# Moving one of sixteen row blocks of a turn from TensorE's one-hot fetch to POOL's gathers in a graph network kernel

## The chip, the cores and the metric

The kernel runs on one core of a Trainium2 chip. The metric is the device time of one execution in microseconds (us). A core has five engines with a queue each: TensorE (PE; its weight loads are counted apart as PEld), VectorE (DVE), ScalarE (ACT), GpSimd (POOL) and SyncE (SP, which only starts transfers), and 16 DMA engines. Matmul results go to PSUM, everything else on the chip lies in SBUF, and tables live in HBM.

## The reference

A graph has 6,250 nodes with 64 channels and 200,000 edges sorted by their target `dst`. First come three attention layers (GATv2, 4 heads of 16 channels), then one layer that sums over the edges, then batch normalisation and two small matrices. Cut to what matters:

```python
xl = (x @ Wl).reshape(N, H, O)
xr = (x @ Wr).reshape(N, H, O)
s = jax.nn.leaky_relu(xl[src] + xr[dst], NEG_SLOPE)
e = jnp.einsum('eho,ho->eh', s, a)
ex = jnp.exp(e - segment_max(e, dst)[dst])
alpha = ex / (segment_sum(ex, dst)[dst] + 1e-16)
out = segment_sum(xl[src] * alpha[:, :, None], dst) + b
...
msg = jax.nn.relu(x[src] + edge_attr @ W_edge.T + b_edge)
h = x + segment_sum(msg, dst)
```

What costs is `xl[src]` (and `x[src]`): 200,000 random rows of a table, in each of the four layers.

## The kernel before, in words

**Tiling.** The edges are padded to 128 x 1568: each of the 128 partitions holds a run of J = 1568 consecutive edges. A turn handles G = 16 edges of every partition, so a layer has TURNS = 98 turns, written as PAIRS = 49 loop passes of two turns, with k = 0 and 1 for the two halves of double buffers. For a turn the rows `xl[src]` are needed as 16 blocks of 128 rows (68 numbers each: 64 channels and 4 precomputed parts of the scores). They are put in `sb_xl`, one half for each k.

**Two ways to fetch a block.** The constant SHARES says how many blocks TensorE fetches, in two shares: `((0, 2), (2, 4))`, blocks 0 and 1 in the first share and 2 and 3 in the second. GE is their number (4), GD = G - GE the number left to POOL (12).

- POOL (`turn_gathers`, the recorded line is `gather`, L460) issues one indirect DMA for each of its GD blocks: 128 rows of 272 bytes from the table in HBM. Before the first of a turn it waits until the rows of the turn two before, in the same half, have been used (`s_used[k]`), and for the indices. Nothing else is in POOL's queue within a layer. Ahead of a layer's gathers it scatters 49 blocks of marks (L464), behind them it gathers the node rows.
- TensorE (`pe_gather`, L548) multiplies a one-hot matrix `sb_hot` by the table, which it keeps in SBUF in two parts (`sb_xl_parts`): for each block 7 groups x 2 parts = 14 matmuls of 128 x 476 into one PSUM bank of `pG`. Each result holds 7 candidate rows, and VectorE picks the right one in three steps (`select_stage`, L1038, copies with a mask `sb_pick_turn`, on all blocks of a share at once: 3, 2 and 1 rows of 68). ScalarE copies the row to `sb_xl` (`rows_copied`).

**The one-hot matrices.** They are built in layer 0 by VectorE (`build_one_hot`, L1030: seven comparisons of a turn's GE * 128 codes), stored as bf16 to HBM by SP (`hots`), and loaded again in the later layers. ScalarE widens them from bf16 to `sb_hot`, one share at a time (`widen`, recorded as `sb_hot<-sb_wide`); the second share of a turn in `widen_second`, in the middle of the turn, the first in `widen_first`, at its end.

**The order in an attention turn.** VectorE: the addition (`sb_s`, L1098), which waits for both shares' copied rows, for the spread `xr` and for all of POOL's gathers; the scores (L1100 to L1108); then, interleaved by hand, the three selections of the next turn's first share, the weighted rows `sb_v_g` (L1129, which frees the half of `sb_xl` for POOL), `begin_xr` (L1069), in layer 0 the comparisons, the scan of `xr` (L1077), and the three selections of the second share between three pieces of the scan of sums (L1080). ScalarE, after the sums: it hands out the turn (`sb_turn_out`), starts its store, widens the first share, copies the carry and the mask `sb_pick_turn`, and goes on to the weights. TensorE fetches two turns ahead; a share waits for its one-hot part and for the copy of the share's rows before.

**In the edge-sum layer** (`linear_turn`) POOL may refill a half after the addition (L1263) alone. VectorE selects both shares in a row behind ScalarE's mask, which stands behind the widening of both shares; TensorE adds four matmuls a turn for the edge features (L602).

The change touches the constant SHARES (L45), and through it GE and GD (L46, L47), the sizes EC and HOT, and all the functions named above. Many of ScalarE's operations are recorded under the one line of the helper `copy` (L639).

```python
for q in range(len(SHARES)):
    dve.wait_ge(s_rows[q], turn_all + 1)
dve.wait_ge(s_xl[k], (use + 1) * (16 * GD))
tt(s[:], xl[:, k, :, 0:C], xr.rearrange("p c g -> p g c"), ALU.add).then_inc(s_added, 1)
```

Of the kernel before, what the change touches and what calls it, by code (L numbers as in the profile page):

```python
# [41 lines left out]
J = 1568  # L42
TURNS = J // G
PAIRS = TURNS // 2
SHARES = ((0, 2), (2, 4))  # L45
GE = SHARES[-1][1]  # L46
GD = G - GE  # L47
EP = P * J
# [24 lines left out]
def build(nc, t):  # L73
    with ExitStack() as ctx:
# [455 lines left out]
        def _(pe):  # L530
# [7 lines left out]
            def pe_gather(copied, q, k):  # L538
# [3 lines left out]
                if q:  # L542
                    pe.wait_ge(s_pg[q - 1], copied + 1)
                    pe.sem_inc(s_passed, 1)
                for a in range(*SHARES[q]):
                    for m in range(GB):
# [6 lines left out]
            def attention_layer(l):  # L553
# [16 lines left out]
                with pe.Fori(0, PAIRS) as i:  # L570
                    for k in range(2):
                        for q in range(len(SHARES)):
                            pe.wait_ge(s_wide[q], l * TURNS + 2 * i + (k + 1))
# [18 lines left out]
            with pe.Fori(0, PAIRS) as i:  # L592
                for k in range(2):
                    for q in range(len(SHARES)):
                        pe.wait_ge(s_wide[q], 2 * i + (LAYERS * TURNS + k + 1))
# [41 lines left out]
        def _(act):  # L637
            def copy(out, in_):
                return act.activation(out, in_, ACT.Copy)  # L639
# [13 lines left out]
            def rows_copied(selected, used, q, k):  # L653

                act.wait_ge(s_sel[q], selected)
                act.wait_ge(s_used[k], used)
                lo, hi = SHARES[q]
                copy(xl[:, k, GD + lo:GD + hi, :], pG[:, lo:hi, 0:TW]).then_inc(s_rows[q], 1)
# [17 lines left out]
            def widen(ready, filled, used, k, q):  # L676
# [4 lines left out]
                act.sem_inc(s_passed, 1)  # L681
                lo, hi = SHARES[q]
                copy(hot[k][:, :, lo * P:hi * P], staged[k][:, :, lo * P:hi * P]).then_inc(s_wide[q], 1)
# [684 lines left out]
```

## Time and profile before

| what | value |
|---|---|
| time, median of 3 runs | 6963.43 us (6963.22 to 6965.17) |
| the profiled execution | 6963.48 us, its span 6960.7 us |
| busy, share of the span | TensorE 79%, weight loads 64%, VectorE 72%, ScalarE 68%, POOL 70% |
| TensorE's mean granted clock | 0.916 of full speed |
| DMA | 1018.62 MB, 146 GB/s over the span |
| most frequent groups | matmul L548 x21952, gather L460 to `sb_xl` x4704, selection L1038 x2352 |
| issues | one-hot rows loaded x294 and stored x98, 896 KB each |

How to read the rows of the next section: times are us from the span's start. A row of the timeline has the start, the length, the engine, the line and operation, output and input with their shapes, the number of instructions merged in it, and in brackets the idle time of the engine just before it with what ended it ("issue" is time in which the engine waited for nothing that the profile shows). A row of the waits has the total in us, how often, and the longest. A row of the stretches has start and end, length, then for PE, PEld, DVE, ACT and POOL the busy us and in brackets the instructions, then the granted TensorE clock, the DMA engines' busy share and GB/s.

### The profile page before, as it was taken

Reading aid. Unit: us, or ns where it says so; the run is one execution under the profiler, and the core shown is the slowest. Engines: PE = TensorE matmul, PEld = TensorE weight load, DVE = VectorE, ACT = ScalarE, POOL = GpSimd, SP = SyncE. Lnnn points to the kernel's source line nnn. Section 1 sums busy time; section 2 is a strip of 40 time slices with the busy share of each in tenths; the row PEclk is TensorE's granted clock in tenths of the full one; section 3 lists DMA queues with packets and bytes.
Section 4 is the critical chain, followed back from the end, with each engine's and each line's share of the span. In section 5 each row is a group of like instructions: output and inputs, shape, how many; then the busy total and the mean of one; then the engine's idle time right before and its main releaser. Section 6 shows DMA issues by size and latency. Waiting matters only on the chain.

```text
span 6960.7 us, 90896 instructions
## 1 busy us (share of the span) xinstructions
PE 5523.2 (79%) x22976; PEld 4472.0 (64%) x22976; DVE 5041.0 (72%) x7664; ACT 4700.1 (68%) x6139; POOL 4838.8 (70%) x5111
## 2 busy tenths in 40 slices
PE   0587887788847888888865888888883999999995
PEld 0466666666635777777754777777762777777773
DVE  6588888888856988888864998888884343434342
ACT  0477777777736888888853888888881555555553
POOL 2666666666667777777767777777775777777774
PEclk9999899999968999999976999999996999999996
DMA  8355555555524555555543555555552444444441
GB/s 351 109 148 149 149 149 149 149 149 149 149 86 134 166 166 160 165 165 164 166 116 102 166 166 163 165 166 160 166 156 55 131 134 136 129 136 128 136 128 45
DMA packets 419825, 1018.62 MB, mean 146 GB/s; under 512 B 162514, under 2 KB 195268, under 8 KB 415446
## 3 DMA queue, kind: packets, MB, share of 16 engines
q1 hardware_dynamic: 194242, 560.85, 24.8%
q0 software_dynamic: 164208, 181.25, 15.9%
q10 hardware_dynamic: 61348, 276.27, 9.8%
q14 instruction: 23, 0.19, 0.0%
q8 instruction: 4, 0.07, 0.0%
HBM read 633.43 MB, written 384.49 MB: 146 GB/s over the span
## 4 chain that ended last, share of the span: by engine, by line
POOL 30%; issue 28%; DVE 19%; ACT 17%; ACTq 2%; DMA 2%; PE 2%; DVEq 1%; POOLq 0%; SPq 0%
POOL sb_xl L460 25%; ACT sb_turn_out L639 7%; DVE pG L1038 7%; DVE sb_s_run L1080 5%; POOL sb_hot_f L460 3%; ACT pB L639 3%; ACT sb_hot L639 3%; ACT sb_v_in L639 2%; POOL marks L464 2%; DVE sb_wide L1030 2%; DVE sb_s L1263 2%; PE pG L548 1%; DVE pB L1077 1%; DVE sb_XR L984 1%; ACT L639 1%
## 5 line engine op out<-in xcount | busy, mean ns | idle before, releaser
L548 PE MATMUL pG<-sb_xl_parts,sb_hot 128*128 128x476 f32 x21952 | 5187.9, 395 | 1033.2 <-ACT sb_xl L639 684.8
L460 POOL DMA_INDIRECT sb_xl<-xl_table,sb_idx x4704 | 4443.9, 945 | 1717.6 <-issue 1439.0
L548 PEld LDWEIGHTS pG<-sb_xl_parts,sb_hot 128*128 128x128 f32 x21952 | 4273.6, 198 | 1987.6 <-issue 1356.9
L1038 DVE COPY_PREDICATED pG<-sb_pick_turn,pG 128x408 f32<-128x408 int32 (+2 forms) x2352 | 1019.1, 435 | 1083.0 <-ACT sb_pick_turn L639 963.4
L639 ACT ACTIVATE sb_hot<-sb_wide 128x1792 fp32r<-128x1792 bf16 x784 | 1320.3, 1697 | 308.0 <-ACT sb_turn_out L639 284.1
L1080 DVE TENSOR_TENSOR_SCAN sb_s_run<-pB,sb_v_in 128x272 f32<-128x272 f32 (+2 forms) x1075 | 1084.5, 1017 | 24.4 <-ACT sb_turn_out L639 4.0
L639 ACT ACTIVATE sb_turn_out<-sb_s_run 128x1088 f32<-128x1088 f32 (+1 forms) x392 | 835.2, 2131 | 2.6 <-DVE sb_s_run L1080 2.6
L639 ACT ACTIVATE sb_xl<-pG 128x136 f32<-128x136 f32 (+2 forms) x826 | 243.2, 297 | 820.7 <-DVE pG L1038 735.7
L1077 DVE TENSOR_TENSOR_SCAN pB<-sb_same_c,pB 128x1024 f32<-128x1024 f32 x294 | 672.1, 2286 | 0.1
L639 ACT ACTIVATE sb_v_in<-sb_v_g 128x1024 f32<-128x1024 f32 x291 | 595.2, 2045 | 0.0
L639 ACT ACTIVATE pB<-sb_mark 128x960 f32<-128x960 f32 x294 | 551.3, 1875 | 10.2 <-DMA sb_mark<-marks 1.2
L1098 DVE TENSOR_TENSOR sb_s<-sb_xl,pB 128x1024 f32<-128x1024 f32 x294 | 357.8, 1217 | 134.9 <-DMA sb_xl<-xl_table,sb_idx 133.2
L639 ACT ACTIVATE sb_same_c<-sb_same 128x960 f32 (+1 forms) x294 | 306.3, 1042 | 211.5 <-DVE sb_xr_carry L1162 109.3
L1102 DVE TENSOR_REDUCE sb_e_in<-sb_lr 128x64 f32<-128x1024 f32 x294 | 359.1, 1221 | 10.0
L1100 DVE SCALAR_TENSOR_TENSOR sb_lr<-sb_s,pB 128x1024 f32<-128x1024 f32 x294 | 358.9, 1221 | 10.1
L1129 DVE TENSOR_TENSOR sb_v_g<-sb_xl,pB 128x1024 f32<-128x1024 f32 x291 | 355.1, 1220 | 10.0
L1030 DVE TENSOR_SCALAR sb_wide<-sb_wide,sb_code_no 128x512 bf16<-128x512 int16 x686 | 218.9, 388 | 8.5 <-DMA sb_wide<-codes 3.1
L841 ACT ACTIVATE sb_v_in<-sb_s 128x1024 f32<-128x1024 f32 x98 | 199.4, 2035 | 14.6 <-DVE sb_s L1263 1.4
L559 PE MATMUL pG<-sb_ident,sb_h 128*64 128x128 f32 x147 | 35.3, 417 | 215.6 <-DVE sb_h L906 140.5
L639 ACT ACTIVATE pB<-sb_same 128x544 f32 (+1 forms) x98 | 62.5, 638 | 211.3 <-DVE sb_s_run L1080 211.3
L464 POOL DMA_INDIRECT marks<-sb_XR,sb_first_edge x147 | 145.1, 987 | 79.9 <-issue 79.9
L639 ACT ACTIVATE sb_v_in<-sb_s_run 128x68 f32<-128x68 f32 (+1 forms) x389 | 125.5, 323 | 97.9 <-DVE sb_s_run L1080 88.8
(199 smaller groups left out, 2429.1 us busy)
## 6 DMA issues: line engine op xcount, KB each, us to landing
sb_wide<-hots SPq DMA_DIRECT2D x294, 896.0 KB
state_rows<-sb_turn_out ACTq DMA_DIRECT2D x294, 576.0 KB
sb_mark<-marks SPq DMA_DIRECT2D x294, 512.0 KB
hots<-sb_wide SPq DMA_DIRECT2D x98, 896.0 KB, 4.1
sb_xl<-xl_table,sb_idx POOLq DMA_INDIRECT x4704
marks<-sb_hot_f ACTq DMA_DIRECT2D x32, 1568.0 KB
agg_rows<-sb_turn_out ACTq DMA_DIRECT2D x98, 512.0 KB
sb_wide<-codes SPq DMA_DIRECT2D x98, 128.0 KB, 5.5
```

The source lines that it names most:

```text
L460: return pool.indirect_dma_start(out=dst, out_offset=None, in_=table, in_offset=bass.IndirectOffsetOnAxis(ap=index, axis=0))
L464: return pool.indirect_dma_start(out=table, out_offset=bass.IndirectOffsetOnAxis(ap=index, axis=0), in_=src, in_offset=None)
L548: product = pe.matmul(pG[:, a, 0:GB * TW], hot[k][:, m, a * P:(a + 1) * P], xl_part[part][:, m * GB * TW:(m + 1) * GB * TW], start=(m == 0 ...
L639: return act.activation(out, in_, ACT.Copy)
L1030: ins = ts(staged[k][:, m, :], code[k], code_no[:, m:m + 1], None, ALU.is_equal)
L1038: return dve.copy_predicated(rows[:, :, 0:n], over(pick_turn[:, k, stage, lo:hi], n), rows[:, :, at:at + n])
L1077: dve.tensor_tensor_scan(xr_flat, same_c[:].rearrange(flat3), xr_flat, 0.0, ALU.mult, ALU.add).then_inc(s_xr, 1)
L1080: return dve.tensor_tensor_scan(s_run[:, lo:hi, :].rearrange(flat3), factors[:, 0:(hi - lo) * G1], v_in[:, lo:hi, :].rearrange(flat3), 0.0 ...
L1098: tt(s[:], xl[:, k, :, 0:C], xr.rearrange("p c g -> p g c"), ALU.add).then_inc(s_added, 1)
L1100: done(dve.scalar_tensor_tensor(out=lr[:], in0=s[:], scalar=0.0, in1=blocks(a_turn, G), op0=ALU.max, op1=ALU.mult)); steps_done()
L1102: done(red(e_turn.rearrange("p h g -> p g h"), lr[:].rearrange("p g (h o) -> p g h o", h=H), AX.X, ALU.add)); steps_done()
L1129: tt(v_g[:].rearrange("p g (h o) -> p g h o", h=H), xl_heads, weights, ALU.mult).then_inc(s_used[k], 1)
```

## The change

One constant changes: the second share has one block instead of two.

```diff
@@ -42,7 +42,7 @@
 J = 1568
 TURNS = J // G
 PAIRS = TURNS // 2
-SHARES = ((0, 2), (2, 4))
+SHARES = ((0, 2), (2, 3))
 GE = SHARES[-1][1]
 GD = G - GE
 EP = P * J
```

So GE goes from 4 to 3 and GD from 12 to 13. In each turn TensorE fetches blocks 0 and 1 in its first share and block 2 in its second (42 matmuls instead of 56), POOL gathers 13 blocks. The codes of a turn, EC = GE * 128, go from 512 to 384, and a one-hot matrix, HOT = 7 * EC, from 3584 to 2688 columns. The selections, the row copy and the widening of the second share work on one block.

## Rows read from the trace of the kernel before

**Rows 1.** Busy time by stage: layer 0, layer 1, edge-sum layer

```profile
290.00:1980.00 1690.00, 1344.81 (x5394) 1106.50 (x5392) 1505.06 (x2513) 1282.43 (x1693) 1087.61 (x1152) 0.90 0.51 148
2119.00:3605.00 1486.00, 1292.25 (x5490) 1064.27 (x5490) 1317.71 (x1868) 1228.58 (x1662) 1110.77 (x1176) 0.95 0.57 162
...
5325.00:6833.00 1508.00, 1404.36 (x5880) 1094.18 (x5880) 617.75 (x907) 860.19 (x881) 1112.57 (x1176) 0.99 0.46 129
```

**Rows 2.** Waits in layer 1, from 2119 to 3590 us

```profile
POOL sb_xl L460 <- issue: 356.6, 1170, 0.3
...
DVE sb_s L1098 <- DMA sb_xl<-xl_table,sb_idx: 65.4, 83, 1.2
```

**Rows 3.** Timeline, layers 1 and 2: first and last gathers, and an addition

```profile
2118.94 0.96 POOL L460 DMA_INDIRECT sb_xl<-xl_table,sb_idx  x1 [0.30 <-issue]
...
2151.16 0.94 POOL L460 DMA_INDIRECT sb_xl<-xl_table,sb_idx  x1 [2.55 <-DVE sb_v_g L1129]
...
3589.14 0.95 POOL L460 DMA_INDIRECT sb_xl<-xl_table,sb_idx  x1 [0.30 <-issue]
...
3591.70 1.22 DVE L1098 TENSOR_TENSOR sb_s<-sb_xl,pB 128x1024 f32<-128x1024 f32 x1 [1.17 <-DMA sb_xl<-xl_table,sb_idx]
...
3743.14 0.96 POOL L460 DMA_INDIRECT sb_xl<-xl_table,sb_idx  x1 [0.30 <-issue]
...
5213.01 0.94 POOL L460 DMA_INDIRECT sb_xl<-xl_table,sb_idx  x1 [0.30 <-issue]
```

**Rows 4.** Timeline, early in layer 1: ScalarE hands out two turns in a row

```profile
2173.14 2.17 ACT L639 ACTIVATE sb_turn_out<-sb_s_run 128x1088 f32<-128x1088 f32 x1
...
2187.84 2.16 ACT L639 ACTIVATE sb_turn_out<-sb_s_run 128x1088 f32<-128x1088 f32 x1
```

**Rows 5.** Timeline, layer 0: the first gather, the first and the last addition

```profile
258.51 0.97 POOL L460 DMA_INDIRECT sb_xl<-xl_table,sb_idx  x1 [0.30 <-issue]
...
284.76 1.21 DVE L1098 TENSOR_TENSOR sb_s<-sb_xl,pB 128x1024 f32<-128x1024 f32 x1
...
1968.31 1.20 DVE L1098 TENSOR_TENSOR sb_s<-sb_xl,pB 128x1024 f32<-128x1024 f32 x1
```

**Rows 6.** Waits in layer 0, from 301 to 1970 us

```profile
POOL sb_xl L460 <- DVE sb_v_g L1129: 260.3, 95, 3.5
```

**Rows 7.** Timeline, edge-sum layer: the fifth and the last gather, the last addition

```profile
5346.08 0.95 POOL L460 DMA_INDIRECT sb_xl<-xl_table,sb_idx  x1 [0.30 <-issue]
...
6814.65 0.94 POOL L460 DMA_INDIRECT sb_xl<-xl_table,sb_idx  x1 [0.30 <-issue]
...
6827.29 1.20 DVE L1263 TENSOR_TENSOR sb_s<-sb_xl,pB 128x1024 f32<-128x1024 f32 x1
```

**Rows 8.** Timeline of VectorE in one turn of layer 0, and its next mask

```profile
1214.30 0.59 DVE L1038 COPY_PREDICATED pG<-sb_pick_turn,pG 128x408 f32<-128x408 int32 x1 [0.66 <-ACT sb_pick_turn L639]
...
1217.09 2.17 DVE L1030 TENSOR_SCALAR sb_wide<-sb_wide,sb_code_no 128x512 bf16<-128x512 int16 x7
...
1221.38 0.56 DVE L1038 COPY_PREDICATED pG<-sb_pick_turn,pG 128x408 f32<-128x408 int32 x1
...
1223.31 0.42 DVE L1038 COPY_PREDICATED pG<-sb_pick_turn,pG 128x272 f32<-128x272 int32 x1
...
1224.41 0.28 DVE L1038 COPY_PREDICATED pG<-sb_pick_turn,pG 128x136 f32<-128x136 int32 x1
1224.60 0.71 DVE L1080 TENSOR_TENSOR_SCAN sb_s_run<-pB,sb_v_in 128x272 f32<-128x272 f32 x1
...
1232.34 0.59 DVE L1038 COPY_PREDICATED pG<-sb_pick_turn,pG 128x408 f32<-128x408 int32 x1 [2.14 <-ACT sb_pick_turn L639]
```

**Rows 9.** TensorE in layer 0: a short stretch, and two shares in the timeline

```profile
1200.80:1203.80 3.00, 3.00 (x8) 2.55 (x9) 3.00 (x7) 3.00 (x4) 2.19 (x3) 0.50 0.15 23
...
1200.78 8.68 PE L548 MATMUL pG<-sb_xl_parts,sb_hot 128*128 128x476 f32 x28 [4.08 <-ACT sb_xl L639]
...
1217.63 6.30 PE L548 MATMUL pG<-sb_xl_parts,sb_hot 128*128 128x476 f32 x28 [1.72 <-ACT sb_xl L639]
```

## The prediction

> **What bounds the kernel now.** I read the stages first [rows 1]: three attention layers and one edge-sum layer, each of 98 turns, hold 1690 + 2 x 1486 + 1508 = 6,170 of 6,961 us (layer 2 runs like layer 1). No engine is near full in all of them, so the averages say little; what counts is who waits for whom inside a turn, and that differs by stage.
>
> In layers 1 and 2 it is POOL. Its waits [rows 2] are almost all of the kind "issue", 0.30 us at a time and never more: the step between two gathers. One layer has 1,176 gathers, busy 1110.77 us together [rows 1], 0.945 each. From the first to the last start in layer 1 there are 1,470.20 us for 1,175 steps [rows 3]; one start waited 2.55 us for VectorE instead of 0.30, so a step is (1470.20 - 2.25) / 1175 = 1.2493 us, and a turn of 12 gathers is 14.99 us. VectorE, on its side, waits for the gathered rows: 65.4 us in 83 turns [rows 2]. TensorE, VectorE and ScalarE alone could go faster: early in the layer, while VectorE still catches up with rows already there, ScalarE hands out a turn every 2187.84 - 2173.14 = 14.70 us [rows 4].
>
> In layer 0 it is VectorE and ScalarE together. From the first to the last addition of a layer (L1098) 1968.31 - 284.76 = 1683.55 us pass, 17.36 us a turn [rows 5], for here VectorE also builds the one-hot blocks (L1030). POOL waits for VectorE, 260.3 us in this layer [rows 6]; it has slack.
>
> In the edge-sum layer the two are level: POOL's starts from the fifth gather to the last take 6814.65 - 5346.08 = 1468.57 us for 1,171 steps [rows 7], 15.05 us a turn against POOL's own 14.99, and the last addition (L1263) comes 12.6 us after the last gather's start, so it waits for the chain of the other engines and not for the gather.
>
> **The change, part by part.** *POOL, one gather more a turn.* It adds 98 steps of 1.2493 us to a layer, 122.4 us, and where POOL sets the pace they are all on the path.
> - Layer 1: 1273 steps x 1.2493 = 1590.4 us from first to last start instead of 1470.2. The wait of 2.55 us goes: VectorE's release came at about 2151, and now POOL is busy until 2118.94 + 26 x 1.2493 = 2151.4. What follows the last gather (addition 2.56 us after its start [rows 3]) stays. **+120.2 us.**
> - Layer 2: 5213.01 - 3743.14 = 1469.87 before, 1590.4 after: **+120.5 us.** The first gather of a layer follows the scatters of marks, which don't change.
> - Edge-sum layer: 1269 steps x 1.2493 = 1585.4 us after 5346.08 is 6931.5; with 2.56 us to the addition, 6934.0, against 6827.29: **+106.7 us.** It pays less, as the other engines' tail was longer here than the gather's.
>
> *TensorE, ScalarE and VectorE, one block less a turn.* The second share has one block instead of two: 14 matmuls less of 56, half of a 1.70 us one-hot widening, half of three selections, a quarter of seven comparisons. In layers 1 to 3 all of this lies beside POOL's 16.24 us and is worth nothing. If that cover were gone it would be worth the selections' 0.4 us a turn.
>
> In layer 0 it counts where it is VectorE's. Both VectorE's and ScalarE's stretch from the last sum to the next mask are untouched: ScalarE hands out, widens the first share, and VectorE waits for its mask, 0.66 or 2.14 us [rows 8]. What shortens is VectorE's way from the mask to the last sum. The selections of the second share take 0.56, 0.42 and 0.28 us for 408, 272 and 136 elements [rows 8], 1.03 ns an element over 0.14 us; half the elements save 0.21 + 0.14 + 0.07 = 0.42 us. The seven comparisons on 512 columns take 2.17 us in one turn [rows 8], at most 0.33 us each with the step to the next operation. If 0.06 of it is fixed, as between selections (one of 136 elements lets the next start after 0.19 us), 384 columns save 0.067 us each, 0.47 us. Bounds: nothing, and a quarter of 7 x 0.33, 0.58 us; I take 0.47, as the part that goes with columns is clearly most of it. Together 0.89 us in the 95 turns that build, 0.42 in the others: 85.4 us. At the layer's start the first addition waits for the second share of turn 0, which is 14 matmuls shorter (half of the 6.30 us for 28 [rows 9]), one selection set and one comparison set: 3.15 + 0.42 + 0.47 = 4.0 us. **-89.5 us.** The widening (0.85 us less) sits in front of a wait of ScalarE for VectorE's scan and gains nothing.
>
> Does POOL allow it? The new turn is 17.36 - 0.89 = 16.47 us, POOL's 13 x 1.2493 = 16.24. It fits, by 0.23 us. The floor is a POOL that never waits: 258.51 + 1273 x 1.2493 + 2.56 = 1851.4 against 1968.31 [rows 5], so layer 0 can't gain over 116.9 us. If the comparisons save nothing and the start neither, it gains 98 x 0.42 = 41 us.
>
> *Transfers.* The stored and loaded one-hot rows shrink from 896 to 672 KB, the gathers grow by 35 KB a turn; the DMA engines are half busy [rows 1]. Nothing. Before layer 0 some operations on the codes get shorter while VectorE waits for weights: nothing.
>
> *TensorE's clock* is the one thing that could turn against the change. TensorE idles longer. In layer 0, 28 matmuls after 4.08 us of idle took 8.68 us, at 1.2 GHz at first (granted 0.50), and 6.30 us at 2.4 GHz after 1.72 us of idle [rows 9]. A turn is now 8.68 + 0.5 + 3.15 = 12.3 us in 16.24, and in the edge-sum layer 1.9 us more for the edge product: it stays hidden, and I book nothing.
>
> **Sum.** The profiled execution took 6963.48 us (span 6960.7, 2.8 around it), 0.05 over the median of the runs. 6963.5 - 89.5 + 120.2 + 120.5 + 106.7 = **7221 us**, 3.7% slower.
>
> **Rivals.**
> - *Faster: POOL's gathers aren't the limit.* The place is POOL's step in layers 1 to 3. If the 0.30 us between gathers were slack that other waits leave, the 13th would fit, and the turn would be what the other engines allow: 14.70 - 0.42 = 14.28 in layers 1 and 2, about 15.05 - 0.85 - 0.42 = 13.8 in the edge-sum layer (it widens both shares on its path). That gives -2 x 98 x 0.71 = -139, -123 and -90: 6612 us. It decides at a step under 14.28 / 13 = 1.10 us. Against it: 1,170 gaps in a layer and none over 0.3 us but those on VectorE [rows 2], also in layer 0 where POOL has time. Chance 1%.
> - *Slower still: TensorE falls to 1.2 GHz for good.* Eight matmuls fit in 3.0 us there, 0.40 us each as an estimate [rows 9], so 42 take 16.8 us, with 0.5 between shares and 0.7 to the next rows 18.0 us a turn, 1.76 over POOL. For three layers 98 x 3 x 1.76 = +517, and layer 0 would give its gain back and lose 98 x 0.6 = 60 more: about 7890 us. Against it: in the fullest stage, the edge-sum layer, TensorE was granted 0.99 of full speed [rows 1], and 18 us of matmuls in 18 would be fuller still; the point from which it decides is a turn's matmuls above 16.24 us. Chance 3%. The Trainium skill speaks for this case: "TensorE: Matmul & The Clock Gate" (section "Why this matters for your kernels") asks for no gap above about 3 us between bursts of matmuls, or the clock halves. The change makes such a gap in every turn, and by the rule each turn starts slow; the trace agrees for gaps of 4.08 and 1.72 us, and it is why this rival has 3% and not less.
> - *Layer 0 goes by POOL.* VectorE saves more than I think, or lateness of POOL reaches the additions: -117 instead of -90, 7194 us. Chance 12%.
> - *Layer 0 hardly gains.* The comparisons have a fixed cost, or another wait takes the place: -41, 7270 us. Chance 14%.
> - *The change doesn't act*, as the split is taken from elsewhere: GD, the code tables and every loop are computed from SHARES, so below 1%, 6963 us.
>
> The forecast itself gets 69%.
>
> **How the numbers follow.** The bounds of the one unknown, layer 0, are 7194 and 7270; each of the POOL terms may be off by a few us at its edges (a first wait, a landing). The range is 7190 to 7268. A difference under 0.2% (14 us) can't be told from none. Only the faster rival lies below: faster 1%, the same 1%, slower 98%.
>
> **What would show it.** Right: gathers x5,096, still 0.945 us and 0.30 apart; first to last start 1590 us in layers 1 and 2; VectorE waiting for gathered rows in nearly every turn of layers 1 to 3, in layers 1 and 2 about 0.8 + 1.25 + 0.42 = 2.5 us each; POOL's wait for VectorE in layer 0 down from 2.7 us a turn to about 0.5; the last addition of layer 0 near 1879; TensorE's first share of a turn often near 8.7 us. Wrong: a gather step that differs from 1.249, ScalarE or TensorE as VectorE's last wait in layers 1 to 3, or a layer 0 turn far from 16.5 us.

## The result and the profile after

The changed kernel takes **7222.12 us** (median of 8 runs, 7221.35 to 7224.30), the kernel before on the same chip 6963.21 us (8 runs, 6961.91 to 6965.17): ratio 1.0372, 95% interval 1.0361 to 1.0383, so 3.7% slower. The forecast was 7221. The profiled execution took 7225.36 us, the longest of this kernel's, and its span is 7223.4, 262.7 us over the span of before.

I read the stages first, for the bound differed from stage to stage. The busy time by stage of the changed kernel: layer 0, layer 1, layer 2, edge-sum layer (columns as in [rows 1]).

```profile
290.00:1897.00 1607.00, 1113.56 (x4032) 901.87 (x4030) 1420.92 (x2506) 1195.56 (x1689) 1186.68 (x1249) 0.81 0.50 141
2036.00:3640.00 1604.00, 1132.99 (x4118) 918.56 (x4118) 1274.53 (x1865) 1137.06 (x1662) 1202.23 (x1274) 0.81 0.50 138
3780.00:5380.00 1600.00, 1132.12 (x4116) 918.03 (x4116) 1271.91 (x1861) 1136.16 (x1660) 1201.64 (x1274) 0.81 0.50 138
5490.00:7095.00 1605.00, 1236.46 (x4508) 938.96 (x4508) 580.61 (x898) 779.07 (x879) 1205.93 (x1274) 0.89 0.41 109
```

Layer 1 has 1,274 gathers instead of 1,176 and 4,118 matmuls instead of 5,490. POOL is busy 91 us longer in it; TensorE, VectorE and ScalarE are busy 159, 43 and 92 us less, and the layer still ends later. The timeline of the changed kernel gives the edges of each stage, first and last gather and first and last addition:

```profile
258.55 0.96 POOL L460 DMA_INDIRECT sb_xl<-xl_table,sb_idx  x1 [0.30 <-issue]
...
280.97 1.21 DVE L1098 TENSOR_TENSOR sb_s<-sb_xl,pB 128x1024 f32<-128x1024 f32 x1
...
1885.13 1.22 DVE L1098 TENSOR_TENSOR sb_s<-sb_xl,pB 128x1024 f32<-128x1024 f32 x1 [0.28 <-DMA sb_xl<-xl_table,sb_idx]
...
2035.74 0.96 POOL L460 DMA_INDIRECT sb_xl<-xl_table,sb_idx  x1 [0.30 <-issue]
...
3625.26 0.95 POOL L460 DMA_INDIRECT sb_xl<-xl_table,sb_idx  x1 [0.30 <-issue]
...
3627.90 1.22 DVE L1098 TENSOR_TENSOR sb_s<-sb_xl,pB 128x1024 f32<-128x1024 f32 x1 [2.92 <-DMA sb_xl<-xl_table,sb_idx]
...
3779.18 0.96 POOL L460 DMA_INDIRECT sb_xl<-xl_table,sb_idx  x1 [0.30 <-issue]
...
5368.68 0.95 POOL L460 DMA_INDIRECT sb_xl<-xl_table,sb_idx  x1 [0.30 <-issue]
...
5371.39 1.22 DVE L1098 TENSOR_TENSOR sb_s<-sb_xl,pB 128x1024 f32<-128x1024 f32 x1 [2.98 <-DMA sb_xl<-xl_table,sb_idx]
...
5494.55 1.18 POOL L460 DMA_INDIRECT sb_xl<-xl_table,sb_idx  x1 [37.02 <-issue]
...
7087.51 0.94 POOL L460 DMA_INDIRECT sb_xl<-xl_table,sb_idx  x1 [0.30 <-issue]
...
7090.28 1.22 DVE L1263 TENSOR_TENSOR sb_s<-sb_xl,pB 128x1024 f32<-128x1024 f32 x1 [5.15 <-DMA sb_xl<-xl_table,sb_idx]
```

Two edges of the kernel before, the last addition of layer 2 and the first gather of the edge-sum layer:

```profile
5215.72 1.22 DVE L1098 TENSOR_TENSOR sb_s<-sb_xl,pB 128x1024 f32<-128x1024 f32 x1 [1.18 <-DMA sb_xl<-xl_table,sb_idx]
...
5338.41 1.14 POOL L460 DMA_INDIRECT sb_xl<-xl_table,sb_idx  x1 [36.79 <-issue]
```

Set against these and [rows 3, 5, 7]:

| stage | before, us | after, us | difference | forecast |
|---|---|---|---|---|
| layer 0, last addition | 1968.31 | 1885.13 | -83.2 | -89.5 |
| layer 1, first gather to last addition | 1472.76 | 1592.16 | +119.4 | +120.2 |
| layer 2, the same | 1472.58 | 1592.21 | +119.6 | +120.5 |
| edge-sum layer, the same | 1488.88 | 1595.73 | +106.9 | +106.7 |

They sum to +262.7, the whole difference of the spans. So three stages pay for one that gains. Between the first and last gather of layer 1 lie 3625.26 - 2035.74 = 1589.52 us for 1,273 steps: 1.2486 us a step, whatever TensorE does beside it. The waits of the changed kernel say the same from both sides. Layer 1, from 2035 to 3625 us:

```profile
POOL sb_xl L460 <- issue: 388.0, 1273, 0.3
...
DVE sb_s L1098 <- DMA sb_xl<-xl_table,sb_idx: 240.2, 96, 2.9
```

The edge-sum layer, from 5500 to 7080 us:

```profile
DVE sb_s L1263 <- DMA sb_xl<-xl_table,sb_idx: 207.7, 97, 4.3
```

Layer 0, from 301 to 1880 us:

```profile
POOL sb_xl L460 <- DVE sb_v_g L1129: 39.9, 45, 1.2
```

POOL never waits in layer 1 for anything but its own next step. VectorE waits for gathered rows in 96 turns, 240.2 / 96 = 2.50 us each, where it had waited 65.4 us [rows 2]; in the edge-sum layer it now waits for them as well, where the last addition had come 12.6 us after the last gather's start. In layer 0 POOL's wait for VectorE is down from 260.3 us [rows 6] to 39.9: its slack there is nearly used up. The row of the addition at 1885.13 shows how thin it is, for that addition waited 0.28 us for rows.

### The profile page after: what moved, and what is told of

Its sections match the earlier page's. It is cut to its first block, busy times and chain, and to the rows that moved or that the text cites. A ratio compares the mean times of both kernels' runs of the same rounds, so it can differ in the third digit from the quotient of the medians.

```text
span 7223.4 us, 80312 instructions
## 1 busy us (share of the span) xinstructions
PE 4804.1 (67%) x17488; PEld 3819.2 (53%) x17488; DVE 4845.4 (67%) x7664; ACT 4354.8 (60%) x6139; POOL 5217.1 (72%) x5503
## 3 DMA queue, kind: packets, MB, share of 16 engines
q0 software_dynamic: 176752, 194.92, 16.3%
## 4 chain that ended last, share of the span: by engine, by line
POOL 51%; issue 26%; ACT 8%; DVE 8%; DMA 4%; ACTq 1%; PE 1%; POOLq 0%; DVEq 0%; SPq 0%
POOL sb_xl L460 46%; ACT sb_turn_out L639 3%; POOL sb_hot_f L460 3%; ACT pB L639 2%; DVE pG L1038 2%; POOL marks L464 2%; DMA sb_xl<-xl_table,sb_idx 2%; DVE sb_s_run L1080 2%; ACT sb_v_in L639 1%; DVE sb_wide L1030 1%; DMA sb_idx<-src_edges 1%; DVE sb_XR L984 1%; ACT L639 1%; DVE pB L1077 1%; ACTq L715 1%
## 5 line engine op out<-in xcount | busy, mean ns | idle before, releaser
L460 POOL DMA_INDIRECT sb_xl<-xl_table,sb_idx x5096 | 4821.4, 946 | 1616.3 <-issue 1572.8
L548 PE MATMUL pG<-sb_xl_parts,sb_hot 128*128 128x476 f32 x16464 | 4468.0, 435 | 2000.7 <-ACT sb_xl L639 1648.0
L548 PEld LDWEIGHTS pG<-sb_xl_parts,sb_hot 128*128 128x128 f32 x16464 | 3621.0, 224 | 2888.2 <-issue 2331.7
L1038 DVE COPY_PREDICATED pG<-sb_pick_turn,pG 128x136 f32<-128x136 int32 (+4 forms) x2352 | 853.0, 365 | 978.2 <-ACT sb_pick_turn L639 876.3
L639 ACT ACTIVATE sb_hot<-sb_wide 128x1792 fp32r<-128x1792 bf16 (+1 forms) x784 | 1025.5, 1321 | 315.4 <-ACT sb_turn_out L639 199.9
L639 ACT ACTIVATE sb_xl<-pG 128x136 f32<-128x136 f32 (+3 forms) x826 | 220.4, 269 | 793.1 <-DVE pG L1038 710.9
L1098 DVE TENSOR_TENSOR sb_s<-sb_xl,pB 128x1024 f32<-128x1024 f32 x294 | 356.5, 1213 | 488.4 <-DMA sb_xl<-xl_table,sb_idx 487.2
L639 ACT ACTIVATE pB<-sb_mark 128x960 f32<-128x960 f32 x294 | 531.8, 1809 | 14.3 <-DMA sb_mark<-marks 1.9
L744 ACT ACTIVATE pB<-sb_wf_arg 128x64 f32<-128x64 f32 x294 | 66.1, 225 | 448.0 <-DVE sb_wf_arg L1108 448.0
L1263 DVE TENSOR_TENSOR sb_s<-sb_xl,pB 128x1024 f32<-128x1024 f32 x98 | 119.7, 1221 | 212.9 <-DMA sb_xl<-xl_table,sb_idx 212.9
```

The lines of the kernel that those rows point to most:

```text
L460: return pool.indirect_dma_start(out=dst, out_offset=None, in_=table, in_offset=bass.IndirectOffsetOnAxis(ap=index, axis=0))
L548: product = pe.matmul(pG[:, a, 0:GB * TW], hot[k][:, m, a * P:(a + 1) * P], xl_part[part][:, m * GB * TW:(m + 1) * GB * TW], start=(m == 0 ...
L1038: return dve.copy_predicated(rows[:, :, 0:n], over(pick_turn[:, k, stage, lo:hi], n), rows[:, :, at:at + n])
```

## The experiments

Chips differ a little: the kernel before took 6963 us on the first, and 6969, 6968, 6973 and 6964 on those below. So each time is compared with the kernel before on the same chip. The kernel before has a trace of the first chip alone, so lengths of single layers are set against that one, and differences of 1 or 2 us between them can be the chip's.

### 1. The 13th gather without the missing block

To the kernel before I add one gather a turn whose rows nobody uses, and let the addition wait for it. TensorE keeps its four blocks.

```diff
+GX = GD + 1
...
+        spare = sb("spare", [P, 2, TW])
...
+                gather(spare[:, k, :], xl_table, idx[:, k, 0:1]).then_inc(s_xl[k], 16)
...
-                dve.wait_ge(s_xl[k], (use + 1) * (16 * GD))
+                dve.wait_ge(s_xl[k], (use + 1) * (16 * GX))
```

> The kernel before, with a 13th gather a turn into a spare tile that nobody reads; TensorE keeps its 4 blocks. If POOL's step is the price (theory), layers 1 and 2 go from 1470 to 1589.5 us between first and last gather, the edge-sum layer grows by 107, and layer 0, where POOL has slack, doesn't move: 6963.4 + 119.3 + 119.6 + 106.9 = 7309 us, that is 87 above the changed kernel. If part of the loss in layers 1 to 3 of the changed kernel came from TensorE's lower clock (rival), this kernel, whose TensorE works as before, loses less in them: under 7290 us.

Measured: 7318.48 us (median of 4 runs) against 6969.05, ratio 1.0502 (1.0484 to 1.0519), +349.4 us. Layer 0 stayed (last addition 1969.37 us), the others took 1593.3, 1593.0 and 1594.1 us from first to last gather. The waits of this kernel in layer 1:

```profile
DVE sb_s L1101 <- DMA sb_spare<-xl_table,sb_idx: 196.9, 94, 2.6
```

VectorE waits for the rows that it doesn't need. The gather alone makes the full loss in three layers, with a TensorE that works as before. That is 3.6 us more than expected (345.8), and its steps, 1.2516 and 1.2514 us in layers 1 and 2, are longer than the 1.2486 that the expectation took. In layer 0 it costs nothing that shows: there POOL has room for it.

### 2. The missing block without the 13th gather

To the changed kernel: POOL fetches only 12 of its 13 blocks, so the output lacks one block of each turn.

```diff
+GX = GD - 1
...
-                        turn_gathers(l * PAIRS + i, k, range(GD))
+                        turn_gathers(l * PAIRS + i, k, range(GX))
```

> The changed kernel without one of its 13 gathers: block 12 of each turn isn't fetched at all, so the output lacks it. This is what TensorE's, ScalarE's and VectorE's relief is worth alone. Theory: layer 0 gains 83 to 90 us, layers 1 and 2 stay at POOL's 14.98 us a turn and gain only the 2.25 us of a first wait each, the edge-sum layer goes from 15.05 to 14.98 a turn and loses its tail, 16 us: 6963.4 - 85 - 4.5 - 16 = 6858 us. Rival (the other engines, not POOL, set the pace of layers 1 and 2): a turn of 14.3 us there, 6858 - 2 x 98 x 0.7 = 6720 us. If TensorE's low clock binds anywhere: above 6880 us.

Measured: 6873.17 us (4 runs, 6866.76 to 6875.02), ratio 0.9863 (0.9847 to 0.9880), -95.9 us where -105 was expected. The execution that was traced is the fastest of the four, 6866.76 us. Layer 0 ends at 1889.30 instead of 1968.31. Layers 1 and 2 take 1470.2 and 1470.0 us from first to last gather, as long as in [rows 3]. The waits of layer 1:

```profile
POOL sb_xl L461 <- issue: 358.1, 1175, 0.3
...
DVE sb_s L1100 <- DMA sb_xl<-xl_table,sb_idx: 119.1, 92, 1.6
```

A quarter fewer matmuls of the fetch, and less work for VectorE and ScalarE, give layers 1 and 2 nothing but the first wait of POOL (2.55 us in [rows 3], now gone), and steps of 1.2513 and 1.2511 us instead of 1.2493 hide even that: their turn is 12 steps of POOL. The edge-sum layer gains 16.5 us from first gather to last addition (1472.4 instead of 1488.9). 9.9 of them are its tail: the last addition comes 2.7 us after the last gather's start, where it was 12.6 [rows 7]. The other 6.6 are steps between gathers that had been longer. These are the terms that made its forecast 106.7 and not 120. The rival that saw POOL's steps as slack falls with this run: under it layers 1 and 2 would have gone by the other engines.

Together, 1 and 2 are the change taken apart: +349.4 and -95.9 give +253.5. The whole gives 258.9 and 267.5 on the two chips where it ran beside the kernel before. The sum of the parts is smaller, and the traces say why. The 16.5 us of tail and longer steps in the edge-sum layer and the first waits in layers 1 and 2 (2.25 us each over a plain step) go in experiment 1 as well as in experiment 2, but in the whole change they go only once. Counted once, the parts give +274.5, now somewhat more than the whole. 4 us of that are layer 0's, which ended at 1885.13 in the changed kernel and at 1889.30 here, on another chip; the rest, 3 to 11 us, is not placed, and the two wholes are themselves 9 us apart.

### 3. One block more on the same way

```diff
-SHARES = ((0, 2), (2, 4))
+SHARES = ((0, 1), (1, 2))
```

> TensorE fetches 2 blocks, POOL 14 (shares of one and one). Theory: POOL now sets the pace of layer 0 too, 14 x 1.2486 = 17.48 us a turn against 17.36 of the kernel before, so the gain there turns to a loss of 5 us; layers 1 and 2 take 1371 x 1.2486 = 1711.8 us from first to last gather, +241.6 each; the edge-sum layer +229: 7681 us. Rival (VectorE's relief goes on paying in layer 0): 85 us less, 7590 us.

Measured: 7767.98 us (one run) against 6969.05, +799 where +718 was expected. The turn of layer 0 did come under POOL: its last addition moved to 1998.20, behind that of the kernel before. But 81 us more were lost than 14 steps a turn explain. I looked for steps that are longer. Timeline of POOL in layer 1 of this kernel:

```profile
2288.45 0.94 POOL L460 DMA_INDIRECT sb_xl<-xl_table,sb_idx  x1 [0.31 <-issue]
...
2291.38 0.94 POOL L460 DMA_INDIRECT sb_xl<-xl_table,sb_idx  x1 [1.99 <-issue]
2292.63 0.94 POOL L460 DMA_INDIRECT sb_xl<-xl_table,sb_idx  x1 [0.30 <-issue]
```

A gap of 2.0 us instead of 0.3 comes back every 112 gathers, 12 times a layer, 20.5 to 21 us in each layer: some 83 us in all, about the miss. (The edge-sum layer has one longer gap more at its start, but so have the other kernels.) Without them, layer 1 is (1733.21 - 20.5) / 1371 = 1.2492 us a step. At 12 or 13 gathers a turn there is no such gap in layers 1 and 2.

### 4. The gaps: the loop's passes or the count?

The kernel of experiment 3 has 28 gathers in a pass of POOL's loop, so 112 are four passes. I write the loop as 7 passes of 14 turns.

```diff
-            with pool.Fori(0, PAIRS) as i:
-                for k in range(2):
-                    turn_gathers(i + LAYERS * PAIRS, k, range(GD))
+            with pool.Fori(0, 7) as i:
+                for r in range(7):
+                    for k in range(2):
+                        turn_gathers(7 * i + (r + LAYERS * PAIRS), k, range(GD))
```

> The kernel with 2 blocks by TensorE and 14 gathers (e3_two_blocks: 7768 us, 82 above what its step gives, and all of it in gaps of 2.0 us in POOL's queue after every 112th gather, which is every fourth pass of its loop of 28), with the loop of POOL written as 7 passes of 14 turns (196 gathers). If the gaps belong to the passes of the loop and its length (theory): their place moves, at most one a pass, 7 a layer, and the time goes down by 35 to 80 us. If they belong to the number of gathers, whatever the loop (rival): a gap after every 112th as before, 12 a layer, and 7768 us.

Measured: 7786.30 us (one run) against 6972.99, +813; its steps are 1.253 us, on a chip where the changed kernel has such steps too (experiment 6). The gaps are where they were, 12 a layer, after 112 gathers each, and no others of that size in layers 1 and 2. From its timeline:

```profile
2297.57 0.95 POOL L460 DMA_INDIRECT sb_xl<-xl_table,sb_idx  x1 [1.99 <-issue]
...
2439.68 0.95 POOL L460 DMA_INDIRECT sb_xl<-xl_table,sb_idx  x1 [2.12 <-issue]
```

My theory, the passes of the loop, falls; the rival, the count of gathers, fits. But 112 gathers are also eight turns of 14, and no run here tells these two apart. The second question was whether the gaps need TensorE's smaller part, or only the 14th gather. I add a spare gather to the changed kernel, with the edits of experiment 1:

> The changed kernel (3 blocks by TensorE, 13 gathers) with a 14th gather a turn into a spare tile that nobody reads. The long passes left it open why the kernel with 2 blocks has a gap of 2.0 us after every 112th gather. If the gaps come with 14 gathers a turn, whatever TensorE does: 12 a layer here too, and about the time of e3_two_blocks, 7768 to 7790 us. If they come from what else is different with 2 blocks (sizes of the one-hot rows, TensorE's share): no gap, 14 x 1.2486 to 1.2515 us a turn, 7685 to 7705 us.

Measured: 7782.52 us (one run) against 6964.19. TensorE fetches three blocks, and the gaps are there all the same, 12 a layer after 112 gathers each. Layers 1 and 2 take 1734.1 and 1735.0 us from first to last gather. So they come with 14 gathers a turn. What in POOL or its queue makes them stays open.

### 5. Three blocks in layer 0 only

If the bound differs by stage, so should the split. To the kernel before: in layer 0 TensorE fetches three blocks and POOL 13, in the other layers four and twelve. The one-hot blocks are still built for four.

```diff
+SHARES_0 = ((0, 2), (2, 3))
...
+            pool_layer(0, list(range(GD)) + [G - 1])
+            with pool.Fori(1, LAYERS) as l:
+                pool_layer(l, range(GD))
...
-                for a in range(*SHARES[q]):
+                for a in range(*now['pe'][q]):
...
-                lo, hi = SHARES[q]
+                lo, hi = now['dve'][q]
```

> Layer 0 with 3 blocks by TensorE and 13 gathers, all other layers as before the change (4 and 12). The one-hot rows are still built and stored for 4 blocks, as layers 1 to 3 need them. Theory: VectorE saves its 0.42 us of selections in 97 turns and 3.6 us at the start, POOL's 16.23 us a turn stays under VectorE's 16.94: last addition of layer 0 at about 1924, 6963.4 - 44 = 6919 us, better than both kernels. The distance of layer 0 to the changed kernel's (last addition at 1885.1) is then the comparisons' share, about 40 us. Rival (layer 0 of the changed kernel gained from something else than VectorE's operations, as less DMA traffic of one-hot rows): no gain here, 6963.

Measured: **6921.57 us** (5 runs, 6920.66 to 6923.19), ratio 0.9934 (0.9920 to 0.9947): 46 us (0.7%) faster than the kernel before, and so faster than both. Layer 0 of this kernel on VectorE:

```profile
1190.89 2.18 DVE L1046 TENSOR_SCALAR sb_wide<-sb_wide,sb_code_no 128x512 bf16<-128x512 int16 x7
...
1195.18 0.34 DVE L1054 COPY_PREDICATED pG<-sb_pick_turn,pG 128x204 f32<-128x204 int32 x1
...
1923.73 1.19 DVE L1117 TENSOR_TENSOR sb_s<-sb_xl,pB 128x1024 f32<-128x1024 f32 x1
```

The comparisons are as long as before (2.18 us for seven), the selection of the second share is the short one. The layer ends at 1923.73, 44.6 us earlier than in [rows 5]; the changed kernel ended another 38.6 us earlier. So this run splits the gain of layer 0: 44.6 us go with the shorter share. The other 38.6, 0.41 us in each of the 95 turns that build, go with the smaller comparisons; the smaller one-hot stores came with them and were not tried apart, but the comparisons' own busy time falls by about as much, 41.2 us (below).

### 6. TensorE's clock

To the changed kernel: TensorE does the matmuls of the second share twice, so it idles less and is clocked higher.

```diff
-                for a in range(*SHARES[q]):
+                for a in [a for a in range(*SHARES[q]) for again in range(1 + q)]:
```

> The changed kernel, but TensorE computes the block of its second share twice, so it has 56 matmuls a turn as before, and nothing else changes. Theory (TensorE is hidden at either clock): the granted clock goes up from 0.81 in the attention layers, the time stays, 7222 us within 5. Rival (the idle time and the low clock matter, through the time of the first share): a higher clock makes it faster by more than 10 us. If TensorE with 56 matmuls and a slow start (8.5 + 0.5 + 6.3 = 15.3 us, and 17.2 with the edge product) is late: up to 98 us slower in the edge-sum layer.

Measured: 7237.89 us (4 runs), ratio 1.0386 (1.0369 to 1.0404) to the kernel before. The clock rose to 0.900, but no run of the changed kernel stood beside it, and the chip's own steps were a little longer than on the first (1.2513 and 1.2519 us in layers 1 and 2). It decides nothing, so I ran both on one chip:

> The changed kernel again, on the same chip as the next three, to have a yardstick: on the chip of the first four experiments a gather's step was 1.2515 us instead of 1.2486, and the kernel before took 6969 us. If this chip is like that one: 5,096 gathers of which 3,822 bind, 0.003 us each, 11 us above 7222; with a step of 1.2486 7222 to 7226 us.

> The changed kernel with TensorE's second share computed twice, beside the changed kernel itself this time (alone it came 16 us above 7222, on a chip with a longer step). Theory (TensorE hidden at either clock): equal to e8_changed_again within 5 us. Rival (the clock or the added matmuls matter): over 10 us away from it.

Measured: 7240.49 us for the changed kernel (5 runs, 7238.55 to 7243.63), 7244.18 with the second share twice (5 runs, 7243.61 to 7245.41); the kernel before 6972.99 (9 runs). Ratios to it 1.0383 (1.0369 to 1.0398) and 1.0389 (1.0375 to 1.0403). Busy time in layer 1, the changed kernel:

```profile
2058.00:3636.00 1578.00, 1118.63 (x4066) 906.01 (x4064) 1260.60 (x1843) 1125.58 (x1647) 1193.77 (x1258) 0.82 0.46 138
```

The same with the second share twice:

```profile
2063.00:3636.00 1573.00, 1321.81 (x5428) 1087.21 (x5426) 1261.78 (x1844) 1132.56 (x1648) 1189.93 (x1256) 0.92 0.46 138
```

A third more matmuls and a clock of 0.92 instead of 0.82 give nothing back; the medians are 3.7 us apart the other way, and the intervals of the ratios all but coincide. One place in the timelines shows the added work: the first addition of layer 0 waits for the second share and came at 283.89 instead of 280.54 us, the last addition of that layer at 1889.23 instead of 1886.90. The two traced executions as a whole are 0.3 us apart (7243.92 and 7243.63), so the 3.7 us can't be placed in them. That a gain by the clock and a loss by the added work cancel is not the answer in layer 1: there both kernels are 1,273 steps of POOL, 1595.0 us with the second share twice and 1596.5 without, and VectorE's last wait is for gathered rows. The same in layer 0, where VectorE sets the pace: 16.55 us a turn with it, (1889.23 - 283.89) / 97, and 16.56 without. Beyond the start neither the clock nor TensorE's work shows in the time.

### 7. Is a gather's price its bytes?

To the changed kernel: each gather fetches 34 numbers a row instead of 68, from a view of the table with rows of 34, so POOL's rows are not the right ones.

```diff
+            xl_half = xl_table.rearrange("n (a c) -> (n a) c", a=2)
...
-                    gather(xl[:, k, j, :], xl_table, idx[:, k, j:j + 1]).then_inc(s_xl[k], 16)
+                    gather(xl[:, k, j, 0:TW // 2], xl_half, idx[:, k, j:j + 1]).then_inc(s_xl[k], 16)
```

> The changed kernel, but each gather fetches 34 numbers instead of 68 for each of its 128 indices, from a view of the table with rows of 34; POOL's rows are then not the right ones. It asks what a gather's step is made of. Theory (a price for each instruction of 128 rows, whatever their length): the step stays at 1.25 us and the time at that of e8_changed_again within 5 us. Rival (bytes count in it): 0.3 + 0.47 = 0.77 us a step, POOL no longer binds, about 6610 us.

Measured: 7233.07 us (one run), 7.4 us under the changed kernel of the same chip, and so 2.4 us outside the 5 that were expected. The group of gathers with its durations (smallest, median, largest ns) and POOL's queue in this kernel:

```profile
L460 POOL DMA_INDIRECT sb_xl<-xl_table,sb_idx x5096: 938/944/3025, 258.5 to 7094.0; - x196
```

```profile
q0 software_dynamic: 176752, 106.21, 10.6%
```

The same queue in the changed kernel (packets, MB, share):

```profile
q0 software_dynamic: 176752, 194.92, 16.3%
```

The queue moved 106.21 MB instead of 194.92, and the median gather is still 0.944 us. The rival with a step of 0.77 us, about 6610 us in all, is far off. The price is that of the instruction with its 128 rows; the bytes explain at most those 7.4 us. The steps of layers 1 and 2 were 1.2526 and 1.2525 us, against 1.2542 and 1.2538 in the changed kernel of the same chip, and one run can't tell whether that is the bytes.

## Why the prediction was right, and where a size was off

**The sum: closer than its terms.** The forecast of 7221 is 1 us from the median of 7222.12, and that is in part luck. The stages were forecast to add 257.9 us and added 262.7 in the traces, 4.8 more. Nearly all of it is layer 0. The sum started from the traced execution of before, which lay on its median, while the traced one of the changed kernel was 3 us over its own.

**POOL's step: right.** Forecast 98 steps of 1.2493 us more a layer where POOL sets the pace. Experiment 1 made this loss alone, experiment 2 showed that the other engines' relief buys nothing there but a first wait. The step measured 1.2486. The 1.2493 came from one layer with a few longer gathers in it (layer 2 of the same trace has 1.2489), and that is the 0.8 and 0.9 us that layers 1 and 2 came out below.

**VectorE's wait for rows: right.** 2.5 us a turn forecast, 2.50 measured, in 96 of the 98 turns of layers 1 and 2 each. The only other last wait there is one of 0.6 us for ScalarE's copied rows in each layer.

**The edge-sum layer: right.** +106.7 forecast, +106.9 measured; it pays less as its tail of 12.6 us and its longer steps go, and experiment 2 shows both going without any 13th gather.

**Layer 0: right mechanism, one term too large.** The turn of VectorE in layer 0 of the changed kernel, to be set against [rows 8]:

```profile
1199.99 0.59 DVE L1038 COPY_PREDICATED pG<-sb_pick_turn,pG 128x408 f32<-128x408 int32 x1 [0.68 <-ACT sb_pick_turn L639]
...
1202.78 1.70 DVE L1030 TENSOR_SCALAR sb_wide<-sb_wide,sb_code_no 128x384 bf16<-128x384 int16 x7
...
1206.59 0.35 DVE L1038 COPY_PREDICATED pG<-sb_pick_turn,pG 128x204 f32<-128x204 int32 x1
...
1208.32 0.28 DVE L1038 COPY_PREDICATED pG<-sb_pick_turn,pG 128x136 f32<-128x136 int32 x1
...
1209.28 0.21 DVE L1038 COPY_PREDICATED pG<-sb_pick_turn,pG 128x68 f32<-128x68 int32 x1
...
1217.16 0.59 DVE L1038 COPY_PREDICATED pG<-sb_pick_turn,pG 128x408 f32<-128x408 int32 x1 [2.20 <-ACT sb_pick_turn L639]
...
1220.14 2.00 DVE L1030 TENSOR_SCALAR sb_wide<-sb_wide,sb_code_no 128x384 bf16<-128x384 int16 x7
```

The selections save 0.21, 0.14 and 0.07 us, 0.42 together, as forecast. ScalarE's mask is still waited for, 0.68 and 2.20 us in turn, as before. The comparisons are the term that was mis-sized. In all turns together, the changed kernel has this group (busy us, mean ns of one):

```profile
L1030 DVE TENSOR_SCALAR sb_wide<-sb_wide,sb_code_no 128x384 bf16<-128x384 int16 x686 | 177.7, 330 | 8.8 <-DMA sb_wide<-codes 3.3 <-issue 0.3
```

and the kernel before had this one:

```profile
L1030 DVE TENSOR_SCALAR sb_wide<-sb_wide,sb_code_no 128x512 bf16<-128x512 int16 x686 | 218.9, 388 | 8.5 <-DMA sb_wide<-codes 3.1 <-issue 0.3
```

A quarter fewer columns save 41.2 us of busy time in 98 turns, 0.42 a turn, where I took 0.47: more of a comparison is fixed than I had carried over from the selections. The single turn misleads here: the seven comparisons take 1.70 us in one turn and 2.00 in the next, and 2.17 in [rows 8] was likewise a short one of its kernel, whose mean is 218.9 / 98 = 2.23. That is 4.7 of the 6.3 us by which layer 0 gained less; the start gave 3.8 instead of 4.0 us, and a rest of 1.4 us is not placed. The turn is (1885.13 - 280.97) / 97 = 16.54 us against a forecast of 16.47. This is also the answer to the two rivals on layer 0: -83 lies between -41 and -117, near the forecast, with POOL still waiting for VectorE in 45 turns.

**TensorE's clock: falls as feared, costs nothing.** The granted clock of layers 1 and 2 went to 0.81, and a turn of TensorE starts slow. Its timeline in layer 1 and in the edge-sum layer of the changed kernel:

```profile
3003.20 8.53 PE L548 MATMUL pG<-sb_xl_parts,sb_hot 128*128 128x476 f32 x28 [4.63 <-ACT sb_xl L639]
3011.88 3.26 PE L548 MATMUL pG<-sb_xl_parts,sb_hot 128*128 128x476 f32 x14
...
5624.11 9.69 PE L548 MATMUL pG<-sb_xl_parts,sb_hot 128*128 128x476 f32 x42 [3.01 <-ACT sb_xl L639]
...
5656.65 11.22 PE L548 MATMUL pG<-sb_xl_parts,sb_hot 128*128 128x476 f32 x42 [1.92 <-ACT sb_xl L639]
```

The first 28 matmuls take 8.53 us after 4.63 us of idle, partly at 1.2 GHz (granted 0.50), the next 14 take 3.26 us, 0.23 each, at 2.4 GHz. The Trainium skill ("TensorE: Matmul & The Clock Gate", section "Why this matters for your kernels") would have no gap of more than about 3 us between bursts. In layers 1 and 2 the trace agrees: of 190 bursts after more than 3 us of idle within the layers, 183 have a granted clock of 0.50 in their first half microsecond. In the edge-sum layer it does not sort the turns: 42 matmuls at full clock after 3.01 us of idle took 9.69 us, and after 1.92 us of idle 11.22, part of them slow; of 70 bursts after more than 3 us of idle 37 start at the full clock. The measurement decides here, and the two gaps that the prediction compares (4.08 and 1.72 us) were a pair that fits the rule better than the stage does: in layer 0 of the kernel before, 12 of 47 bursts after more than 3 us start at the full clock.

But 12 us of matmuls fit in a turn of 16.24, and experiment 6 shows that a clock of 0.92 brings no time back. The rival in which the clock stays at 1.2 GHz did not come: in the rows of layer 1 the clock recovers within the first share. The row that priced it, eight matmuls in 3.0 us [rows 9], gives 0.375 us each and not the 0.40 of the prediction, but the 0.40 stands: in the same burst of the kernel before matmuls start at 1202.10 and 1204.88 us with seven steps between them, 0.397 us a step.

**Transfers: right to book nothing.** The DMA engines' busy share stayed at 0.50 or lower in every stage.

## What to carry to other kernels

Read the bound stage by stage before you rebalance: a split that helps where one engine sets the pace (layer 0) loses where another does, and a constant for all stages forces one answer on both; taken only where it paid, the same split made the kernel 46 us faster instead of 259 us slower. Where a queue of equal instructions runs with nothing but its own step between them, one more a turn costs its whole step in every turn, and relief for the other engines is worth nothing until that queue waits for them. Price a shortened operation from the mean over all turns and count its fixed part as kept; the one term here that missed by more than 1 us was scaled from a single turn.

## What the runs showed of the hardware that was not expected

- **A gap after every 112th gather.** With 14 gathers a turn POOL makes a step of some 2.9 instead of 1.25 us after each 112 of them (experiments 3 and 4), in three kernels, with loop passes of 28 and of 196 gathers and different work for TensorE; with 12 or 13 a turn layers 1 and 2 have none. It is some 20.5 us a layer. Whether 112 gathers or eight turns bring it, and its cause, are open.
- **A gather is priced by the instruction.** 128 rows of 136 or of 272 bytes both take 0.944 us and the next starts 1.25 us later. The landing shows no gain either: from the start of layer 1's last gather to the addition that waited for it are 3627.90 - 3625.26 = 2.64 us in the changed kernel, 2.59 on the chip of experiment 7, and 2.47 there with half the bytes, in a spread of 2.44 to 2.81 over the layers of these runs. The Trainium skill ("DMA: Bandwidth & Descriptors", section "Anatomy of one DMA — SWDGE (gpsimd) path") puts a transfer of this path at about 2.0 us plus its bytes at 436 GB/s, an estimate of 2.08 us for 34,816 bytes, and most of it is the confirmation of the write. The trace is of that order and longer; the 2.64 us include the 0.95 us of the gather on POOL.
- **The step is not one number.** The mean step in layers 1 and 2 of the changed kernel was 1.2486 us on the chip of the first comparison and 1.2538 to 1.2542 on that of experiment 6, and it took 7222 and 7240 us. Kernels differ on one chip too: 1.2514 to 1.2516 us in experiment 1 and, the gaps left out, 1.2492 in layer 1 of experiment 3. Such a spread is as large as the smaller effects here, and a reason to compare kernels on one chip only and to leave a few us unexplained.
